# First batch's first mixture by every expert on its own transposed rows; seven batches in two routed phases; a retimed order

## What was changed

Batch 0's first mixture no longer goes through a list. Its transposed rows are kept (`z0t`), and all 8 experts are applied to all its 512 rows: `dhid` is one 128-wide quarter of an expert's hidden layer for all 512 rows, `dres` an expert's output for 128 rows, which VectorE scales by the row's share of that expert (0 for six of the eight) and adds to x. `dhid` reads W1 where `split` leaves it in SBUF, and W2 is loaded one expert at a time beside W1. The other seven batches of mixture 1 go in two phases, (1,2,3) with 31 blocks and (4,5,6,7) with 39; mixture 2 keeps its three. That makes 155 blocks. All durations in `STAGES` are rewritten, with latencies of their own, and so the scheduler's order changes throughout.

```diff
-ORDER = [(1, (0, 1)), (1, (2, 3, 4)), (1, (5, 6, 7)), (2, (0, 1)), (2, (2, 3, 4)), (2, (5, 6, 7))]
+ORDER = [of(1, 1, 2, 3), of(1, 4, 5, 6, 7), of(2, 0, 1), of(2, 2, 3, 4), of(2, 5, 6, 7)]
+DENSE = of(1, 0)
...
-    "zin": ("S0.5+2.7 P0.25 A0.38", [(1, 2)], 1),
-    "hid": ("P0.92 A0.62", [(0, 1)], 1),
-    "res": ("P0.97 P0.97 A0.4 S0.5+3.2", [(0, 2)], 1),
-    "stack": ("S1.8+3.5", [], 1),
-    "mrow": ("D1.1 P0.3 A0.58 S1.8+2.4", [(1, 2)], 1),
+    "zin": ("S0.46+2.7 P0.22+0.2 A0.28+0.2",
+            [(1, 2)], 1),
+    "hid": ("P0.89+0.2 A0.49+0.2",
+            [(0, 1)], 1),
+    "dhid": ("P0.88 A0.6",
+            [(0, 1)], 1),
+    "dres": ("P0.97 D0.45",
+            [(0, 1)], 1),
+    "res": ("P1 P1+0.2 A0.3+0.15 S0.5+4.5",
+            [(0, 2)], 1),
+    "stack": ("S1.85+4.8",
+            [], 1),
+    "mrow": ("D1.05 P0.32 A0.48+0.13 S2.86+3",
+            [(1, 2)], 1),
...
+        def hidden(e_, c):
+
+            return (hb[c], (tb[1][2], tb[1][3], tb[1][4], tb[0][4])[c])[e_ % 2]
...
             def sload(n):
                 e.dma_start(P[:, n, :], a["w1"][n]).then_inc(l_raw[n], 16)
                 e.dma_start(last_row(n), a["wr"][n]).then_inc(l_raw[n], 16)
+                e.dma_start(w2r[:, n, :], a["w2"][:, n, :]).then_inc(l_w2[n], 16)
...
+            def dhid(i):                      # TensorE
+                e_, c = divmod(i, NC)
+                o = take("dhid", i, 0, a_dhid.at(i, "h"))
+                w.wait_ge(*a_prep.at(0, "zt"))
+                w.wait_ge(*p_split.at(e_, "w"))
+                mm(o, P[:, e_, 128 * c:128 * c + 128], z0t[:, :], True, True).then_inc(*t_dhid.step(i, "h"))
+                yield
+
+            def dres(i):                      # TensorE
+                e_, j = divmod(i, 4)
...
+                w.wait_ge(l_w2[e_], 16)
+                w.wait_ge(*a_dhid.at(NC * e_ + NC - 1, "h"))
+                mm(o[:, 0:128], ones[:, :], bias[:, 128 * e_:128 * e_ + 128], True, False, skip_group_check=True)
+                for c in range(NC):
+                    t = mm(o[:, 0:128], hidden(e_, c)[:, j, :], w2r[:, e_, 128 * c:128 * c + 128], False, c == NC - 1,
+                           skip_group_check=True)
+                t.then_inc(*t_dres.step(i, "y"))
+                yield
...
+            def dres(i):                      # VectorE
+                e_, j = divmod(i, 4)
+                x = xs[:, DENSE[0][1], j, :]
...
+                e.scalar_tensor_tensor(out=x, in0=shared("dres", i, 0)[:, 0:128], scalar=shares[:, 2, j, e_:e_ + 1], in1=x, op0=ALU.mult,
+                                       op1=ALU.add).then_inc(*d_dres.step(i, "x"))
...
+            def dhid(i):                      # ScalarE
+                e_, c = divmod(i, NC)
+                w.wait_ge(*t_dhid.at(i, "h"))
+                w.wait_ge(*p_split.at(3, "w"))
+                if e_ >= 2:
+                    w.wait_ge(*t_dres.at(4 * (e_ - 2) + 3, "y"))
+                e.activation(flat(hidden(e_, c)[:, :, :]), shared("dhid", i, 0), ACT.Relu).then_inc(*a_dhid.step(i, "h"))
```

More of the change, by code:

```diff
@@ L27, with of @@
 SB = 128
-ORDER = [(1, (0, 1)), (1, (2, 3, 4)), (1, (5, 6, 7)), (2, (0, 1)), (2, (2, 3, 4)), (2, (5, 6, 7))]
+def of(mixture, *batches):
+    return [(mixture, b) for b in batches]
+ORDER = [of(1, 1, 2, 3), of(1, 4, 5, 6, 7), of(2, 0, 1), of(2, 2, 3, 4), of(2, 5, 6, 7)]
+DENSE = of(1, 0)
 PHASES = len(ORDER)
-USES = [(m, b) for m, batches in ORDER for b in batches]
+USES = DENSE + [x for uses in ORDER for x in uses]
 UNIT = {x: q for q, x in enumerate(USES)}
@@ L37, in __init__ @@
     def __init__(self, f):
-        self.units = len(ORDER[f][1])
+        self.units = len(ORDER[f])
         self.tiles, self.blocks = self.units * S // 128, (2 * self.units * S + NE * (SB - 1)) // SB
-        self.unit, self.tile, self.block = 0, 0, 0
+        self.unit, self.tile, self.block = len(DENSE), 0, 0
         if f:
@@ L48 @@
     PHASE.append(Phase(_f))
-OF_UNIT = [f for f in range(PHASES) for _ in range(PHASE[f].units)]
+OF_UNIT = [None] * len(DENSE) + [f for f in range(PHASES) for _ in range(PHASE[f].units)]
 OF_TILE = [f for f in range(PHASES) for _ in range(PHASE[f].tiles)]
@@ L54, with first_tile @@
 SLOTS = KB * SB
+def first_tile(m, b):
+    return 4 * (UNIT[m, b] - len(DENSE))
 def pieces_of(f, start, end):
@@ L103 @@
 STAGES = {
[24 rows of a table removed]
[L128 to L135, removed]
[54 rows of a table added]
+            [(9, 10), (11, 12)], TAILS),
+    "mxb": ("D1.39+0.18 G1.08 D0.1 A1.54+0.15 D1.09+0.17 G1.05 D1.55 D0.6+0.16 G1.05 P0.45+0.2 A0.48+0.15 "
+            "P1.11+0.2 D0.6 S0.1+3",
+            [(9, 10), (11, 12)], TAILS),
[5 rows of a table added]
+            [(6, 7), (8, 9), (10, 11), (12, 13), (16, 17), (22, 23), (24, 25), (26, 27), (28, 29), (30, 31), (32, 33), (34, 35), (36, 38)], TAILS),
 }
@@ L146, in last_block, with mixed @@
     return PHASE[f].block + PHASE[f].blocks - 1
+def mixed(m, b):
+    return ("dres", 4 * NE - 1, 1) if (m, b) in DENSE else ("comb", first_tile(m, b) + 3, 1)
 def follows(stage, u, k):
@@ L153, in follows @@
     if stage == "xload":
-        return [("sload", NE - 1, 0)]
+        return [("sload", 1 if u < 2 else NE - 1, 0)]
     if stage == "late":
@@ L162, in follows @@
         if k == 3:
-            return [("scat", last_tile(OF_UNIT[u - ZR]), 0)] if u >= ZR else []
+            return [("scat", last_tile(OF_UNIT[u - ZR]), 0)] if u >= ZR + len(DENSE) else [("prep", u - ZR, 4)]
         if k == 6:
             return [("first", 0, 0)]
-        return [("route", OF_UNIT[u] - 1, 1)] if k == 9 else []
+        return [("route", OF_UNIT[u] - 1, 1)] if k == 9 and OF_UNIT[u] else []
     if stage == "route":
@@ L176, in follows @@
         return [[("scat", last_tile(OF_PAIR[u]), 0), ("zin", u - ZP, 1)], [], [("hid", sum(PAIRS[u - ZH]) - 1, 0)] if u >= ZH else []][k]
+    if stage == "dhid":
+        return [[("prep", 0, 5), ("split", u // NC, 0)], [("dres", 4 * (u // NC - 2) + 3, 0)]][k]
+    if stage == "dres":
+        return [[("dhid", NC * (u // 4) + 3, 1), ("bias", 0, 3), ("sload", u // 4, 0)], [("prep", 0, 9)]][k]
     if stage == "hid":
-        return [[("zin", PAIR[u][0], 2), ("wload", u, 0)] + ([("res", *PAIR[u - HB])] if u >= HB else []), []][k]
+        return [[("zin", PAIR[u][0], 2), ("wload", u, 0)] + ([("res", *PAIR[u - HB])] if u >= HB else [("dres", 4 * NE - 5, 0)]), []][k]
     if stage == "bias":
@@ L186, in follows @@
         if k == 0:
-            return [("comb", 4 * UNIT[1, u] + 3, 1), ("proj", u - 1, 5)]
+            return [mixed(1, u), ("proj", u - 1, 5)]
         if k == 3:
@@ L208, in follows @@
             return [("val", NB * NG - 1, 2)]
-        return [("comb", 4 * UNIT[2, u] + 3, 1), ("mxb", lane_before(u), 12)] if k == 0 else [("wquant", 0, 4)] if k == 11 else []
+        return [mixed(2, u), ("mxb", lane_before(u), 12)] if k == 0 else [("wquant", 0, 4)] if k == 11 else []
     if stage == "gated":
@@ L222, in network @@
     counts = {"first": 1, "xload": NB - 2, "late": 1, "sload": NE, "split": NE, "wquant": 1, "prep": 2 * NB, "route": PHASES, "scat": NTILE,
-              "bias": 1,
+              "bias": 1, "dhid": NC * NE, "dres": 4 * NE,
               "wload": NBLK, "zin": len(PAIRS), "hid": NBLK, "res": len(PAIRS), "comb": NTILE, "proj": NB, "stack": NB * NG,
@@ L416, in build @@
         part = [[sb(f"{c}part{i}", [128, S], BF16) for i in range(3)] for c in "qk"]
+        z0t, shares = sb("z0t", [128, S]), sb("shares", [128, 3, 4, 8])
         pb = [sb(f"pb{i}", [128, S]) for i in range(2)]
@@ L465, in build @@
         l_raw = [sem(f"l_raw{n}") for n in range(NE)]
-        s_w, l_w2, l_bias = sem("s_w"), sem("l_w2"), sem("l_bias")
+        s_w, l_bias = sem("s_w"), sem("l_bias")
+        l_w2 = [sem(f"l_w2{n}") for n in range(NE)]
         s_slot = [sem("s_slot0"), sem("s_slot1")]
@@ L488, in build @@
         t_hid, a_hid = flow("t_hid", "h"), flow("a_hid", "h")
+        t_dhid, a_dhid = flow("t_dhid", "h"), flow("a_dhid", "h")
+        d_share, t_dres, d_dres = flow("d_share", "g1 g2"), flow("t_dres", "y"), flow("d_dres", "x")
         t_res, a_res = flow("t_res", "y0 y1"), flow("a_res", "y")
@@ L556, in x_ready, with mixture_done, rows_of @@
                 w.wait_ge(*d_head.at(b, "x"))
+        def mixture_done(w, m, b):
+            if (m, b) in DENSE:
+                w.wait_ge(*d_dres.at(4 * NE - 1, "x"))
+            else:
+                w.wait_ge(*d_comb.at(first_tile(m, b) + 3, "y2"))
+        def rows_of(q):
+            return z0t if q == 0 else pb[q % 2]
+        def hidden(e_, c):
+            return (hb[c], (tb[1][2], tb[1][3], tb[1][4], tb[0][4])[c])[e_ % 2]
         def slots_written(w, f):
@@ L593, in late @@
             def late(_):
-                e.dma_start(w2r[:, :, :], a["w2"]).then_inc(l_w2, 16)
                 e.dma_start(wqk[:, :, :], a["wqk"]).then_inc(l_att, 16)
@@ L716, in prep @@
             def prep(q):
-                z, lane = zb[:, q % ZR, :, :], q % 2
```

(63 more changed lines are left out.)

## What the kernel has to compute

```python
x = x + 0.5 * mixture(layernorm(x))          # "mixture 1"
x = x + attention(layernorm(x))
x = x + 0.5 * mixture(layernorm(x))          # "mixture 2"
x = x + 0.5 * mx_linear(layernorm(x))
x = x + gated_layer(layernorm(x))
x = x + 0.5 * mx_linear(layernorm(x))

def mixture(x):                              # 8 experts, the best 2 of each row count
    logits = x @ router_w + router_b
    topk_scores, topk_idx = top_k(logits, 2)
    combine = softmax(topk_scores) placed at topk_idx, 0 elsewhere
    return sum(combine[..., e] * (relu(x @ W1[e] + b1[e]) @ W2[e] + b2[e]) for e in range(8))
```

## Baseline

| what | value |
|---|---|
| median of 3 runs | 965.09 us (964.6 to 970.94) |
| the profiled execution's own time | 967.04 us |
| its span in the trace | 965.2 us |
| TensorE matmul (PE) busy | 830.9 us, 86% |
| VectorE (DVE) busy | 616.3 us, 64% |
| ScalarE (ACT) busy | 551.7 us, 57% |
| GpSimd (POOL) busy | 511.8 us, 53% |
| PE's share of the chain that ended last | 58% |

### One profiled run, no edit

The page is one execution under the profiler, slowest core; times in us unless marked ns, Lnnn a source line. Parts: engine busy times, 40 slices in busy tenths (PEclk is TensorE's granted clock), DMA queues, the critical chain, the costliest instruction groups (busy, mean ns, idle before and its releaser), DMA issues.

```text
span 965.2 us, 23012 instructions
## 1 busy us (share of the span) xinstructions
PE 830.9 (86%) x7489; PEld 609.9 (63%) x7489; DVE 616.3 (64%) x1918; ACT 551.7 (57%) x1221; POOL 511.8 (53%) x714
## 2 busy tenths in 40 slices
PE   2179989899899999899998999899979998855993
PEld 2179979876465565454745565568979896543563
DVE  7550162267678688678987867795323645789657
ACT  2145535435667577576756575676545658536942
POOL 6627445557233236677333387754377525865333
PEclk9999989999999999999999999999999999977997
DMA  8978757786343323454424153522766550100001
GB/s 310 319 255 246 206 145 229 213 228 183 93 129 95 105 82 115 140 142 117 127 68 133 57 173 108 155 75 84 203 177 194 155 151 25 41 25 23 1 1 43
DMA packets 117270, 129.65 MB, mean 134 GB/s; under 512 B 14883, under 2 KB 84643, under 8 KB 117030
## 3 DMA queue, kind: packets, MB, share of 16 engines
q1 hardware_dynamic: 108966, 111.39, 39.0%
q0 software_dynamic: 8192, 16.79, 5.8%
HBM read 87.37 MB, written 40.37 MB: 132 GB/s over the span
## 4 chain that ended last, share of the span: by engine, by line
PE 58%; DVE 11%; POOL 9%; SPq 8%; ACT 5%; issue 5%; DMA 4%; ACTq 0%; DVEq 0%; POOLq 0%
PE bank L701 53%; PE bank L713 5%; POOL yg L1587 5%; DMA Qs<-q_scratch 2%; SPq L682 2%; SPq L659 2%; POOL z_scratch L1575 2%; SPq L671 2%; ACT P L1459 1%; ACT zb L1377 1%; DVE sm_f L1036 1%; SPq L646 1%; DVE sm_m L1213 1%; DMA yg<-y_scratch,pos 1%; SPq L647 1%
## 5 line engine op out<-in xcount | busy, mean ns | idle before, releaser
L1213 DVE TENSOR_REDUCE sm_m<-bank 128x4 f32<-128x512 f32 (+2 forms) x320 | 206.4, 683 | 58.1 <-PE bank L701 53.7
L1459 ACT ACTIVATE P<-bank 128x512 f32<-128x512 f32 x320 | 176.9, 599 | 65.1 <-PE bank L701 63.9
L1609 POOL TENSOR_SCALAR_AFFINE_SELECT P<-P 128x256 f32<-128x256 f32 (+1 forms) x320 | 116.3, 374 | 163.4 <-ACT P L1459 159.5
L701 PE MATMUL bank<-w2r,hb 128*128 x1360 | 188.4, 283 | 0.0
L701 PE MATMUL bank<-zt,wt 128*128 128x128 f32 x1360 | 182.1, 285 | 0.6 <-issue 0.4
L701 PEld LDWEIGHTS bank<-zt,wt 128*128 128x128 f32 x1360 | 166.6, 197 | 10.0 <-issue 5.9
L701 PEld LDWEIGHTS bank<-w2r,hb 128*128 128x128 f32 x1360 | 166.9, 193 | 3.0 <-issue 1.3
L1575 POOL DMA_INDIRECT z_scratch<-zb,pos x128 | 125.8, 983 | 75.9 <-DVE pos L1137 41.0
L1418 ACT ACTIVATE hb<-bank 128x512 f32<-128x512 f32 x170 | 101.3, 596 | 88.0 <-PE bank L701 87.6
L1587 POOL DMA_INDIRECT yg<-y_scratch,pos x128 | 125.2, 978 | 44.7 <-issue 33.5
L701 PE MATMUL bank<-P,Va 128*16 128x512 f32 (+3 forms) x1024 | 91.0, 445 | 0.0
(11 more groups left out here) (218 smaller groups left out, 1352.2 us busy)
## 6 DMA issues: line engine op xcount, KB each, us to landing
wt<-w_scratch SPq DMA_DIRECT2D x170, 256.0 KB
zin<-z_scratch SPq DMA_DIRECT2D x82, 128.0 KB
y_scratch<-yt SPq DMA_DIRECT2D x82, 128.0 KB
q_scratch<-qpart SPq DMA_DIRECT2D x48, 128.0 KB
k_scratch<-kpart SPq DMA_DIRECT2D x48, 128.0 KB
Ks<-k_scratch SPq DMA_DIRECT2D x64, 96.0 KB
Qs<-q_scratch SPq DMA_DIRECT2D x64, 96.0 KB
z_scratch<-P SPq DMA_DIRECT2D x6, 512.0 KB, 5.2
```

Of the source, the lines that this page charges most:

```text
L701: return e.matmul(o, lhs, rhs, start=start, stop=stop, **kw)
L1213: e.tensor_reduce(to, of, AX.X, ALU.max, negate=True).then_inc(*d_max.step(i, f"m{s_}"))
L1459: e.activation(P[:, (2 * i + s_) % PR, :], shared("scor", i, 0, s_), ACT.Exp, scale=SCALE).then_inc(*a_sc.step(i, f"e{s_}"))
L1609: e.affine_select(out=v, in_=v, compare_op=ALU.is_ge, fill=0.0, base=0, channel_multiplier=-1, pattern=pattern).then_inc(*p_sc.step(i, f"m ...
```

## Timing with the edit

Change in run time: +0.62%.

The changed kernel takes 969.63 us (median; 964.17 to 973.79), the kernel before 963.79 us in the same runs: a ratio of 1.0062 with a 95% interval of 1.0049 to 1.0076. The profiled execution took 969.2 us.

What follows compares the result with a forecast made beforehand. TensorE was taken as the bound, busy 830.9 of 965.2 us: 965 + 31 (work) - 26 (hole) - 5 (gap) = 965, then 10 us from the new order gives 955. Predicted 956 us, range 938 to 972 us.

Steps and rivals of the forecast that it cites:

- the trade by itself is even: Over the whole kernel: 31 us more PE work, less 26 us of idleness filled and a 5 us gap closed, leaves 965 us.
- the hole: At the start, 10 to 57 us: PE has 34.6 us of idleness, of which dense work fills some 26 us.
- Attention of batch 0 is ready from about 80 us on: Between the first two phases: batch 0's attention is ready early, so PE's 4.7 us gap there should close.
- About half back, 10 us: PE's 19.7 us of waits for stacked queries and list rows: the new order recovers about half, 10 us, giving 955 us.
- The stated other side: Dense work stalls on late splits or low clock, half the hole filled, new order recovers nothing: about 980 us.

Runs made afterwards that it cites:

- run 66: Not a run's label: by 300 us the three-phase kernel (dense batch 0, new durations, phases (1,2), (3,4,5), (6,7)) had run 66 blocks; it took 945.04 us.

## Looking back

### Why the prediction was wrong

**Main cause.** Working the other seven batches of the first mixture in two large phases, of three and four batches, costs 25 us with the new durations, and the prediction had no term for it. With the dense batch and the new durations kept and those seven batches in three phases (two, three and two), the kernel took 945.0 us in place of 969.6, in spite of 7 blocks more; the line with the grouping was all that was changed. Two more pairs point the same way, though more than the grouping differs in them. With the new durations, no dense batch and 170 blocks, the grouping (0), (1,2,3), (4,5,6,7) took 973.7 us and the grouping (0,1), (2,3,4), (5,6,7) 941.5 us; a part of these 32 us is lost before 200 us. With the old durations, the new grouping and the dense batch together took 977.0 us, the kernel before 964.2. Each grouping is measured with the order that the scheduler makes of it.

That 969.6 us lies inside the forecast's 938 to 972 us is luck: the cost of the grouping was left out, and the gain from the new durations, 22.7 us with the old plan (six phases of two or three batches, batch 0 in a list), was put at 10 us. The two errors have opposite signs.

**What the large phases do.** They leave attention alone. Here is what PE ran from 300 to 400 us in the changed kernel: the matmuls that put in attention's mask (`mk`) and those that multiply its weights by the values (`P,Va`), with shortest, median and longest ns, first and last start in us, and shapes.

```profile
L771 PE MATMUL bank<-mk x221: 187/216/311, 299.8 to 399.9; 64*128 64x64 bf16 x56, 64*128 64x128 bf16 x55
...
L771 PE MATMUL bank<-P,Va x216: 272/486/1061, 302.2 to 397.7; 128*16 128x384 f32 x28, 128*16 128x128 f32 x28, 128*16 128x256 f32 x28, 128*16 128x512 f32 x24
```

And with three phases, where the hidden layers (`zt,wt`) and output layers (`w2r,hb`) of list blocks run beside them:

```profile
L771 PE MATMUL bank<-P,Va x248: 272/390/604, 303.1 to 396.9; 128*16 128x384 f32 x32, 128*16 128x128 f32 x32, 128*16 128x256 f32 x32, 128*16 128x512 f32 x28
...
L771 PE MATMUL bank<-mk x232: 187/202/218, 300.4 to 397.6; 64*128 64x128 bf16 x58, 64*128 64x64 bf16 x58
...
L771 PE MATMUL bank<-zt,wt x104: 275/275/377, 305.6 to 399.9; 128*128 128x128 f32 x104
...
L771 PE MATMUL bank<-w2r,hb x88: 275/275/372, 316.0 to 372.7; 128*128 x88
```

In the same 100 us the three-phase kernel did more attention (248 of the value matmuls against 216) and 192 block matmuls (104 and 88) on top; the changed kernel has no block line at all. The reason is in the order. All 70 blocks of the first mixture were worked off by 300 us, and the second mixture's first list needs batches 0 and 1 through attention, so its blocks begin at 407 us. By 300 us the three-phase kernel had run 66 blocks (531 of their hidden-layer matmuls, 8 to a block), and had the rest to put beside attention. The changed kernel was then already behind with attention: it reached batch 0's output projection at 300.9 us, the three-phase kernel at 287.8. Of these 13 us, 4 blocks more make 8 (at 2.0 us a block), and 3 are idle time of PE between 57 and 300 us (10.5 against 7.5).

The spans of the two kernels differ by 25.0 us. PE's idle time makes 20.4 us of that, and 13.5 us of these lie between 300 and 400 us (18.0 against 4.5). The other 4.6 us are busy time, although the changed kernel has 7 blocks less to do; the next rows show why.

**What attention alone costs.** Ten microseconds at a time, the changed kernel (us, busy of PE, of weight loads, VectorE, ScalarE and GpSimd, then the granted clock):

```profile
310.00:320.00 10.00, 8.44 (x76) 3.64 (x75) 9.79 (x22) 5.52 (x12) 8.61 (x13) 1.00 0.35 101
320.00:330.00 10.00, 8.79 (x114) 4.56 (x113) 9.68 (x33) 7.12 (x16) 9.04 (x19) 1.00 0.34 100
330.00:340.00 10.00, 7.21 (x82) 3.30 (x84) 9.63 (x25) 4.14 (x9) 7.56 (x13) 0.78 0.54 153
340.00:350.00 10.00, 7.35 (x62) 4.04 (x58) 7.29 (x31) 2.87 (x5) 5.87 (x6) 0.71 0.13 36
350.00:360.00 10.00, 7.96 (x44) 5.08 (x46) 8.22 (x26) 6.37 (x15) 6.64 (x11) 0.63 0.10 27
360.00:370.00 10.00, 10.00 (x80) 3.64 (x75) 7.50 (x31) 7.18 (x16) 6.26 (x14) 0.86 0.16 47
370.00:380.00 10.00, 6.10 (x92) 3.19 (x92) 9.69 (x23) 2.27 (x6) 8.10 (x11) 1.00 0.49 141
380.00:390.00 10.00, 7.58 (x52) 2.76 (x50) 9.06 (x25) 6.35 (x12) 7.66 (x13) 0.50 0.66 194
```

VectorE is 97% busy from 310 to 340 us, and 3.4 of PE's 5.6 us of idle time there end with it. From 340 to 370 us VectorE is 77% busy and waits 6.1 us for PE, whose granted clock is 0.63 to 0.86: there PE at its lower clock holds the others up. From 370 to 390 us VectorE is 94% busy and PE waits for it again. The granted clock fell to 0.78 after PE had been busy for 8.4 and 8.8 of 10 us, was back at 1.00 after PE had been busy for the whole of 10 us (360 to 370), and fell to 0.50, which is 1.2 in place of 2.4 GHz, after 6.1 of 10.

What that does to a matmul has to be read from one shape. (The medians of the lines above mix four widths; the kernel before has a median of 486 ns too, at a clock of 0.97.) The value matmuls that are 512 wide, their number, busy us and mean ns from 300 to 400 us, in the changed kernel and with three phases:

```profile
L771 PE MATMUL bank<-P,Va 128*16 128x512 f32 x48 | 8.0, 747 | 0.0
...
L771 PE MATMUL bank<-P,Va 128*16 128x512 f32 x56 | 7.7, 597 | 0.0
```

In the 10 us at 0.50 the same shape took 1047 ns. Over the whole span the 3072 matmuls of attention's scores, masks and values took 264.9 us (121.9, 50.4 and 92.6) against 253.1 us with three phases (116.4, 48.2 and 88.6). The Trainium skill, "TensorE: Matmul & The Clock Gate", section "What's actually happening", says that the gate grants 1.2 or 2.4 GHz by how busy PE has been; the 0.50 and 1.00 above agree (a value between them is a mean over the 10 us). That the waits for VectorE come first and the lower clock follows from them is read from these rows and not shown; no run held the clock up by itself, so their shares stay open.

**Why it reaches the end.** Attention's output projection (row form as above; the first start closes batch 0, the last one batch 7). In the kernel before:

```profile
L701 PE MATMUL bank<-wo,ob x64: 275/275/377, 292.0 to 672.3; 128*128 128x128 f32 x64
```

In the changed kernel:

```profile
L771 PE MATMUL bank<-wo,ob x64: 275/275/582, 300.9 to 673.8; 128*128 128x128 f32 x64
```

With the old plan and the new durations:

```profile
L729 PE MATMUL bank<-wo,ob x64: 275/275/377, 289.9 to 645.9; 128*128 128x128 f32 x64
```

With three phases:

```profile
L771 PE MATMUL bank<-wo,ob x64: 273/275/377, 287.8 to 647.6; 128*128 128x128 f32 x64
```

From the last of these to the end of the span it is 292.9, 293.6, 295.1 and 294.8 us (spans of 965.2, 967.4, 941.0 and 942.4). In the other four runs it is 293.6, 295.3, 295.5 and, where the new plan ran with the old durations, 298.6 us. So the end follows batch 7's attention at nearly the same distance, whatever was changed ahead of it. What moved the time in these runs moved the end of attention; PE's total work (864.9 us in the changed kernel, 860.3 with three phases) and the time at which batch 0's mixture is ready did not decide it.

**Point by point.**

- The dense batch against 15 blocks of a list, "the trade by itself is even": right. The prediction gave PE 31 us more work and 26 us of the hole filled; measured were 34.0 us more, of which 5.9 us are attention's own matmuls, longer at the lower clock (264.9 against 259.0), and 33.5 us filled (idle time from 10 to 57 us fell from 34.6 to 1.1). With batch 0 in a list of its own in place of the dense work, the new plan took 973.7 us against 969.6, so the dense batch is worth 4 us in this plan. In the better grouping it brought nothing: 945.0 us with it and three phases, 941.5 us without it in the old plan.
- "Attention of batch 0 is ready from about 80 us on", so that the 4.7 us gap "between the first two phases" closes: right in the main, though the gap was misread. In the kernel before it lay within the second phase, of which 10 blocks had run by then, and PE waited there for rows that ScalarE normalised for the third phase. In the changed kernel that wait is gone, and batch 0's projections ran just where the forecast wanted them: the last of the first phase's 31 blocks was done at 156.8 us, the first of the second phase began at 161.9 us, and PE idled 1.1 us in between. What the forecast did not see is that this brought attention no further. The statistics of batch 0's attention were taken at 88 us, but the order put list blocks ahead of the projections; its first scores came at 209 us, in the kernel before at 198, and its attention ended 9 us later than before.
- "About half back, 10 us" of the 19.7 us in which PE waited for two kinds of DMA, from the new durations: right in direction, half of it in size. In the changed kernel these waits shrank to 1.1 us, with a new one of 4.2 us. With the old plan they shrank to 0.3 us, and the new durations were worth 22.7 us (941.5 against 964.2); with the new plan they were worth 7 us (969.6 against 977.0).
- The step that failed is the one that is missing. Two phases in place of three were counted only as 15 blocks fewer; that list blocks are also what PE runs beside attention, and that they would run out at 300 us, had no term, and the grouping cost 25 us (969.6 against 945.0). By ratios, going from the kernel before to the changed one step by step: 0.976 for the durations, 1.034 for the grouping (1.0092 / 0.9761), 0.997 for the dense batch (1.0062 / 1.0092), which is 1.006. Taken in another order the steps have other sizes, since the durations are worth less in the new plan.
- The stated other side, a hole only half filled and about 980 us, is not what happened: all but 1.1 us of the hole was filled.

**What stays open.** In the same two-phase plan, blocks of the second phase were held back in the order until attention of batches 1 and 2. That took 969.8 us. Batch 2's attention ended 24 us earlier, and then came a stretch without blocks from 380 to 420 us, with 14.9 us of idle time, and the lead was gone. So later blocks are no cure by themselves, and running out of blocks is not shown to be the whole of the cost: attention of batch 5 ended at 582 us in this kernel, in the changed one and in the one before, with three phases at 556, and why was not found. Nor was it found whether another order of the same two phases closes the gap. Cutting the adds of batches 4 to 7 to one column took 4 us of VectorE's work out of the stretch and gave about 5 us; what VectorE would give if all of that work were gone was not measured.

### What to carry to other kernels

Work that may run any time is worth most beside the stage that can't fill its engines; count not only how much of it a change removes, but when the rest of it runs out. Before adding up engine time, find the point from which the end follows at a fixed distance (here the last attention, 293 to 299 us in all eight kernels) and ask of each term whether it moves that point. Measure the parts of a change apart: here the new durations alone, with the old plan, gave the fastest kernel of all (941.5 us). The Trainium skill, "Perfetto Trace Analysis", section "Optimization Strategy", says that interleaving stretches with different limits may help. Here the grouping that kept list blocks beside attention was worth 24.6 us (945.0 against 969.6), while moving the blocks later within two phases was worth nothing (969.8).

### What the runs showed of the hardware

A stretch in which PE had to wait for VectorE cost PE twice, by the waits and by the clock: from 300 to 400 us, with PE 82% busy, the granted clock was 0.81; with PE 96% busy in the same stretch of the three-phase kernel it was 1.00. The value matmuls that are 512 wide took 747 ns on average in the first and 597 ns in the second, and 1047 ns in 10 us at a clock of 0.50. So more work from another stage went with faster matmuls of this one.

A narrower instruction was not cheaper in proportion: VectorE's adds of gathered rows took 0.41 us each on average with 128 columns and still 0.26 us with one, in that stretch.
